# A post-norm ViT layer with a mixture of experts: the last attention group woven between shared tiles, and all sixteen shared tiles ahead of the routed ones

**Trace summary.** How to read it: one execution, slowest core, us unless ns; L and a number is a source line. 1 busy time by engine, 2 the same in 40 slices (tenths; PEclk the granted TensorE clock), 3 DMA queues, 4 the chain that set the end, 5 groups by cost and what they waited for, 6 DMA issues and landing times.

```text
span 513.2 us, 11867 instructions
## 1 busy us (share of the span) xinstructions
PE 429.6 (84%) x3676; PEld 405.3 (79%) x3676; DVE 341.7 (67%) x1071; ACT 285.0 (56%) x707; POOL 267.7 (52%) x383
## 2 busy tenths in 40 slices
PE   4788989999999999895967789988999999999000
PEld 4677989898989899885957689987999999998000
DVE  2926275665756574757666568769878888875891
ACT  1335363544526363633434468797778888887441
POOL 4102131343443526364563617877877888886671
PEclk9898999999999999996977989999999999999755
DMA  8702403134161705049995234522322333301921
GB/s 310 267 3 95 150 33 127 59 96 184 48 232 32 249 32 186 32 138 361 318 350 164 84 105 128 143 78 63 91 83 77 94 95 89 95 29 36 322 97 38
DMA packets 36954, 66.90 MB, mean 130 GB/s; under 512 B 5836, under 2 KB 24074, under 8 KB 36654
## 3 DMA queue, kind: packets, MB, share of 16 engines
q1 hardware_dynamic: 29502, 47.06, 29.6%
q0 software_dynamic: 5280, 11.12, 6.0%
q10 hardware_dynamic: 2112, 7.96, 3.9%
HBM read 45.42 MB, written 23.77 MB: 135 GB/s over the span
## 4 chain that ended last, share of the span: by engine, by line
PE 45%; issue 15%; POOL 14%; DVE 9%; ACT 8%; SPq 5%; DMA 3%; POOLq 0%; ACTq 0%; DVEq 0%
POOL routed L641 7%; PE p_qkv L1320 7%; PE p_o L1355 6%; PE p_qkv L1328 6%; PE p_o L1348 5%; PE p_row L1284 5%; PE p_qkv L1481 4%; PE p_o L1503 3%; ACT kT L754 3%; POOL ve L631 2%; PE p_lg L1370 2%; PE p_scb L1337 2%; DMA wbuf<-in_w_qkv 2%; PE p_row L1437 1%; SPq L503 1%
## 5 line engine op out<-in xcount | busy, mean ns | idle before, releaser
L641 POOL DMA_INDIRECT routed<-ysb,didx x62 | 77.7, 1253 | 15.4 <-issue 13.6
L1503 PE MATMUL p_o<-W,gT 128*128 (+1 forms) x420 | 80.0, 327 | 0.0
L1481 PE MATMUL p_qkv<-W,XH 128*128 (+1 forms) x234 | 75.3, 377 | 0.1
L818 ACT ACTIVATE gT<-p_scb,lnc 128x128 f32<-128x128 f32 x186 | 71.5, 460 | 1.0 <-PE p_scb L1488 1.0
L1320 PE MATMUL p_qkv<-h0hi,wqkv 128*128 128x256 f32 x288 | 60.8, 291 | 10.2 <-issue 6.0
L1503 PEld LDWEIGHTS p_o<-W,gT 128*128 128x128 f32 x420 | 67.1, 191 | 0.0
L1320 PEld LDWEIGHTS p_qkv<-h0hi,wqkv 128*128 128x128 f32 x288 | 49.2, 195 | 11.8 <-issue 11.0
L802 ACT ACTIVATE g<-p_qkv 128x384 f32<-128x384 f32 x78 | 38.4, 492 | 34.0 <-PE p_qkv L1481 33.9
L626 POOL DMA_INDIRECT slots<-acc,idx x48 | 48.8, 1017 | 13.1 <-issue 11.9
L1481 PE MATMUL p_qkv<-W,XL 128*128 (+3 forms) x156 | 54.2, 348 | 0.0
L1320 PE MATMUL p_qkv<-h0lo,wqkv 128*128 128x256 f32 x192 | 51.6, 286 | 0.0
(11 more groups left out here) (174 smaller groups left out, 993.7 us busy)
## 6 DMA issues: line engine op xcount, KB each, us to landing
xg<-slots SPq DMA_DIRECT2D x62, 130.0 KB, 2.1
kept<-W ACTq DMA_DIRECT2D x13, 576.0 KB, 5.8
W<-kept SPq DMA_DIRECT2D x13, 576.0 KB, 8.0
xin<-in_patches SPq DMA_DIRECT2D x16, 384.0 KB, 5.1
w1raw<-in_fc_w SPq DMA_DIRECT2D x16, 384.0 KB, 3.2
W<-in_fc_w SPq DMA_DIRECT2D x16, 288.0 KB, 8.1
ycomb<-routed SPq DMA_DIRECT2D x16, 288.0 KB, 6.2
slots<-in_spare SPq DMA_DIRECT2D x15, 130.0 KB, 2.4
```

The source lines that it names most:

```text
L641: pool.indirect_dma_start(Y, bass.IndirectOffsetOnAxis(ap=didx[i % NDI][:, 0:1], axis=0), ysb[i % NY][:, :], None, bounds_check=TRASH - 1, ...
L818: last = act.activation(gT[n % 2][:, cols], p_g[:, cols], ACT.Identity, bias=b, scale=w)
L1481: mm = pe.matmul(p_h[h_bank(n)], x, m, start=(k == 0), stop=(k == len(terms) - 1))
L1503: mm = pe.matmul(y, gT[n % 2][:, f * P:(f + 1) * P], c[:, f, :], start=(f == 0 and not last_shared), stop=(f == FC - 1))
```

**Timings so far.**

| what | before |
| --- | --- |
| time, median of three | 514.92 us |
| the profiled execution, its span | 515.09 us, 513.2 us |
| TensorE matmul, weight load busy | 429.6 us, 405.3 us |
| VectorE, ScalarE, GpSimd busy | 341.7, 285.0, 267.7 us |
| mean granted clock of TensorE | 0.935 |
| TensorE matmul busy from 230 to 300 us (seven windows of 10 us added) | 52.15 of 70 us |
| first q, k, v matmul starts | 16.88 us |
| last matmul ends, by the chain | 475.70 us |

**Task.**

```python
h = einsum('bnd,de->bne', patches(x), W)                    # 128 images, 16 tokens each, K = 768
q, k, v = h @ w_q, h @ w_k, h @ w_v                         # 12 heads of 64
attn = softmax(q @ k^T / 8)                                 # within one image's 16 tokens
h = _layernorm(h + (attn @ v) @ w_o + b_o)
scores = h @ gate_w + gate_b; scores[:, 0] = -1e9           # 16 experts, expert 0 is shared
topv, topi = top_k(softmax(scores), 3)
combine = scatter(topv at topi); combine[:, 0] += 1
e = gelu(h @ fc1_w[e] + fc1_b[e])                           # width 384, exact gelu
e = (e - mean) * rsqrt(var + 1e-5) * ln_w[e] + ln_b[e]
y = e @ fc2_w[e] + fc2_b[e]
out = _layernorm(h + sum_e combine[:, e] * y[e])
```

**Patch.** The number of shared tiles ahead of the routed ones goes from 12 to 16. In the last group, whole steps of the pipeline are taken apart (`turn_x`, `hidden`, `turn_g`, `outputs`, and their counterparts on the other engines) and put between the calls of attention, router and ranks. The last projections and the last two transposes of normalised rows get PSUM banks of their own (`p_proj`, `p_t1`). The second-layer weights of experts 3 to 7 are loaded once the last embedding has been computed. GpSimd's scatters (`dispatch`) are split and moved. At the start, the split of the q, k, v weights is spread over three engines, and TensorE computes matmuls of zeros whose results nobody reads (`keep_busy`) there and once more in the last group. `qkv` item 0 issues the six products that need only the high part of the rows first. The diff, cut to its core:

```diff
-HEAD = 12
+HEAD = 16
 SEQUENCE = [("s", j) for j in range(HEAD)] + [("r", i) for i in range(NR)] + [("s", j) for j in range(HEAD, NT)]
...
+def pack_upper(eng, w, raw):
+
+    return eng.tensor_tensor(w[:, 1, :], raw[:, 0, :], w[:, 0, :].bitcast(F32), ALU.subtract)
+
+
+def pack_lower(dve, w, raw):
+
+    dve.tensor_tensor(w[0:H, 3, :], raw[0:H, 1, :], w[0:H, 2, :].bitcast(F32), ALU.subtract)
+    return dve.tensor_tensor(w[H:P, 2, :], raw[H:P, 1, :], w[H:P, 3, :].bitcast(F32), ALU.subtract)
...
+        p_proj = [p_o[:, 0:D]] * (NT - 2) + [p_qkv[1][:, 0:D], p_o[:, 0:D]]
+        p_t1 = [p_row[:, :]] * (NG - 2) + [p_qkv[1][:, :], p_o[:, 512:1024]]
...
+            sp.wait_ge(s_e, NG)
+            for e in range(3, 8):
+                load_kept2(e)
             sp.wait_ge(s_qkv, ITEMS * NG)
             sp.wait_ge(s_res, NG)
-            for e in range(3, 8):
+            for e in range(3, 10):
                 load_kept1(e)
-                load_kept2(e)
-            load_kept1(8)
-            load_kept1(9)
             load_kept_biases(0, 3, 10)
             sp.wait_ge(s_av, NT)
             for e in range(8, 13):
                 load_kept2(e)
                 if e >= 10:
                     load_kept1(e)
-            load_kept1(13)
             sp.wait_ge(s_o, NT)
-            for e in (14, 15):
+            for e in range(13, E):
                 load_kept1(e)
-            for e in (13, 14, 15):
                 load_kept2(e)
...
+            pool.wait_ge(s_wraw[0], 16)
+            pool.wait_ge(s_packa, 1)
+            pack_upper(pool, wqkv[:, :, 0:INNER], wraw[0]).then_inc(s_packq, 1)
             pool.wait_ge(s_packl, 3)
+            pool.wait_ge(s_packa, 3)
...
+                if g_ == NG - 2:
+                    dispatch(NG - 3, 0, 2)
                 norm_group(g_)
             weigh_probs(NG - 1, 0)
-            dispatch(NG - 3, 0, 3)
+            dispatch(NG - 3, 2, 3)
             weigh_probs(NG - 1, 1)
             dispatch(NG - 3, 3)
-            step(-1)
-            step(0)
-            step(1)
-            dispatch(NG - 2, 0, 3)
+            deviation(0)
+            dispatch(NG - 2, 0, 2)
+            deviation(1)
+            dispatch(NG - 2, 2, 4)
             norm_group(NG - 1)
-            step(2)
-            dispatch(NG - 2, 3)
+            deviation(2)
+            dispatch(NG - 2, 4)
+            deviation(3)
             step(3)
             expert_low(E - 2)
             step(4)
+            dispatch(NG - 1, 0, 2)
+            step(5)
+            dispatch(NG - 1, 2, 4)
+            step(6)
+            dispatch(NG - 1, 4)
+            step(7)
             expert_low(E - 1)
-            step(5)
-            step(6)
-            dispatch(NG - 1, 0, 2)
-            step(7)
-            dispatch(NG - 1, 2, 4)
-            step(8)
-            dispatch(NG - 1, 4)
-            for it in range(9, NS + 3):
+            for it in range(8, NS + 3):
                 step(it)
                 if it == CONST_AT:
                     pool.wait_ge(s_b2, 16)
...
+                    act.copy(w[H:P, 3, :], wraw[j][H:P, 1, :])
+                act.copy(w[:, 0, :], wraw[j][:, 0, :]).then_inc(s_packa, 1)
+
+            pack_high(0)
             copy_row(0)
             high0(0)
+            pack_high(1)
+            pack_high(2)
...
+            copy_dup(last - 1)
             high1(last - 1)
-            step(-2)
-            step(-1)
+            high(1)
+            act.wait_ge(s_bkept, 32)
+            gelu(0)
             copy_ot(last, 0)
-            step(0)
-            step(1)
+            gelu(1)
             copy_ot(last, 1)
-            step(2)
+            high(2)
+            copy_g(0)
+            gelu(2)
+            high(3)
+            copy_g(1)
+            gelu(3)
+            high(4)
             copy_dup(last)
+            high1(last)
             step(3)
-            high1(last)
             prep(E - 2)
+            double(E - 2)
             step(4)
+            step(5)
+            step(6)
             prep(E - 1)
-            double(E - 2)
-            step(5)
             double(E - 1)
-            for it in range(6, 10):
+            step(7)
+            for it in range(8, NS + 3):
                 step(it)
-            for it in range(10, NS + 3):
-                step(it)
-                if it == 10:
+                if it == 8:
                     act.wait_ge(s_lncp, 1)
                     act.copy(lnc[:, :, :], p_lnc).then_inc(s_lnc, 1)
                 if it == CONST_AT - 4:
...
                 dve.bn_aggr(mv2[:, j, :], st2[:, j, :]).then_inc(s_f, 1)
 
+            dve.memset(idle[:, :], 0.0).then_inc(s_idle, 1)
             for b in range(2):
                 last = dve.memset(XL[b][H:KB, 1, :].bitcast(F32), 1.0)
             r(dve.memset(x1lo[H:KB, 1, :].bitcast(F32), 1.0))
             for j in range(3):
                 w = wqkv[:, :, j * INNER:(j + 1) * INNER]
                 dve.wait_ge(s_wraw[j], 16)
-                pack_high(dve, w, wraw[j]).then_inc(s_packh, 1)
-                if j == 1:
+                last = dve.tensor_copy(w[0:H, 2, :], wraw[j][0:H, 1, :])
+                if j == 0:
+                    last = dve.tensor_copy(w[H:P, 3, :], wraw[j][H:P, 1, :])
+                last.then_inc(s_packh, 1)
+                dve.wait_ge(s_packh, j + 1)
+                if j > 0:
+                    dve.wait_ge(s_packa, j + 1)
+                    pack_upper(dve, w, wraw[j])
+                pack_lower(dve, w, wraw[j]).then_inc(s_packl, 1)
+                if j == 0:
                     low0(0)
...
                 if g_ > 0:
                     route_slots(g_ - 1)
                     route_count(g_ - 1)
+                if g_ == NG - 2:
+                    mask_scores(g_ + 1, 0)
                 add_residual(g_, 1)
                 if g_ > 0:
                     route_shift(g_ - 1)
...
                         route_weights(g_ - 1)
 
             last = NG - 1
-            mask_scores(last, 0)
-            norm_rows(last - 1)
             sum_scores(last, 0)
             mask_scores(last, 1)
+            low(0)
+            norm_rows(last - 1)
+            sum_scores(last, 1)
+            turn_probs(last, 0)
             low1(last - 1)
-            step(-2)
-            turn_probs(last, 0)
-            sum_scores(last, 1)
-            route_weights(last - 2)
-            step(-1)
+            turn_probs(last, 1)
+            low(1)
+            moments(0)
             route_select(last - 1)
-            turn_probs(last, 1)
             route_order(last - 1)
-            step(0)
+            norm(0)
+            route_slots(last - 1)
+            route_count(last - 1)
+            low(2)
+            moments(1)
             add_residual(last, 0)
-            route_slots(last - 1)
-            step(1)
-            route_count(last - 1)
+            norm(1)
+            low(3)
             add_residual(last, 1)
             route_shift(last - 1)
+            moments(2)
             norm_rows(last)
-            step(2)
+            norm(2)
+            low(4)
+            moments(3)
+            route_weights(last - 2)
+            low1(last)
             step(3)
-            low1(last)
             expert_low(E - 2)
-            step(4)
             route_select(last)
             route_order(last)
+            step(4)
             route_count(last)
-            expert_low(E - 1)
+            route_slots(last)
+            table_tiles()
             step(5)
-            route_slots(last)
+            table_first()
             route_shift(last)
             step(6)
-            table_tiles()
+            table_experts()
             step(7)
-            table_first()
-            step(8)
-            table_experts()
...
                 mm.then_inc(s_e, 1)
...
-                turn_rows(acc[:, GT * g_:GT * g_ + GT, :]).then_inc(s_t1, 1)
+                if g_ == NG - 2:
+                    pe.wait_ge(s_qevac, EVACS * NG)
+                if g_ == NG - 1:
+                    pe.wait_ge(s_ot, NT)
+                turn_rows(p_t1[g_], acc[:, GT * g_:GT * g_ + GT, :]).then_inc(s_t1, 1)
 
             def qkv(g_, item):
...
                 need(pe, s_qevac, EVACS * (g_ if item >= 2 else g_ - 1) + done)
                 bank = p_qkv[item % 2]
-                if item < IC:
+                if item == 0:
+                    need(pe, s_hi0, g_ + 1)
+                    pairs = [(j, k, wqkv[:, k if k == 1 else 2 * (k // 2), j * P:(j + 1) * P], h0hi[:, k // 2, :])
+                             for j in range(2) for k in range(3)]
+                    lows = [(j, 2 * k, wqkv[:, 3 * k, j * P:(j + 1) * P], h0lo[:, k, :])
+                            for j in range(2) for k in range(2)]
+                    for j, k, w, x in pairs:
+                        pe.matmul(bank[:, j * GTOK:(j + 1) * GTOK], w, x, start=(j == 0 and k == 0), stop=False,
+                                  skip_group_check=True)
+                    need(pe, s_lo0, g_ + 1)
```

(70 more changed lines are left out.)

**Estimate beforehand.** TensorE was taken to set the pace in attention groups and routed steps, but a chain over all engines from 230 to 300 us. Terms -3 -1 -9 -3 +7 = -9 gave 505.5 us, between 496 and 514.

**Effect.** New time over old: 0.9481, so faster.

The changed kernel takes 487.58 us, median of four runs (487.35 to 489.9), against 514.89 us before: 0.9481 of it, interval 0.9442 to 0.9521. The profiled execution has a span of 485.5 us (before 513.2) and a mean granted clock of 0.959 (before 0.935). TensorE is busy 422.1 us (before 429.6).

The account below looks back on a forecast made before the run.

Parts of the forecast that it names:

- The products of the high part first: q, k, v item 0 in each group: queries begun before the low part is there, -1 us over seven groups.
- The start: Start of the program: ScalarE and GpSimd take copy and subtraction work off VectorE before the first query matmul, -3 us.
- The last group: Transition, 230 to 300 us: own banks and finer weave give back 9 of about 18 us not busy plus lower-clock costs.
- The routed rows: Between routing table and first rows read back: four more shared tiles make the awaited row load early, -3 us.
- The end: After the last routed tile: first addition waits for copy, scatter and first reload, no longer covered by shared tiles, +7 us.
- Sixteen tiles ahead as a whole: Two terms for four more shared tiles in front: routed rows early, -3 us; uncovered end, +7 us.
- The way to the other side: Sixteen tiles in front only lengthen the stalled stage, end costs 10 us, transition gives nothing: 519 us; slower given 0.09.

**Why the prediction had the direction right and the size wrong.**

The forecast was 505.5 us, a gain of 9; the gain is 27.3 us (514.89 to 487.58). The main cause of it is that TensorE's idle time between matmuls shrinks and that its clock then stays up, most of all in the last attention group. A kernel with only the start and the groups ahead of the last one changed took 501.5 us. With the last group changed too (the shared tiles' steps woven call by call between attention, router and ranks, PSUM banks of their own, matmuls of zeros, scatters and reloads moved; 12 shared tiles ahead in both) it took 484.8 us, 16.7 less. In the traces of the two, from group 6's last projection to the first routed tile, TensorE is idle for 8.5 us less and busy for 7.7 us less, at a mean granted clock of 0.97 instead of 0.80; over whole executions the mean clock is 0.954 to 0.965 in four of the one and 0.935 to 0.939 in four of the other. Ahead of the last group the change gives 13.2 us (514.75 to 501.51 us). Sixteen tiles ahead then cost 2.8 us.

- **The products of the high part first: forecast 1 us over seven groups, measured 8.6 as a whole, of which the traces show 5.8.** This is the first step that failed, a term of the sum sized too small. With that reordering alone the kernel took 506.15 us against 514.75. The profile of the kernel before had the price in it: PE idles for 0.86 us in front of that item in seven groups, 6.0 us in all, put down to "issue". The first matmul after the gap starts 0.10 us after VectorE's low part is done, and with the six products moved ahead of that part the gap is gone, so "issue" was a wait without a named releaser. Each of the seven groups gets some 0.7 us shorter, 5.1 us in all, and the first group gives 0.7 more. The rest of the 8.6 us stays open.
- **The transposes of the probabilities ahead of the expert's low part: not in the forecast, measured 4.5 us.** This part of the change was put at nothing. In the kernel with only the high products first, PE waits 2.7 us in six groups for ScalarE's copies in front of the attention, and 1.4 us once for the transposed probabilities. With the start and the transposes changed as well both waits are gone, and from the second embedding to group 6's last projection it takes 187.42 us instead of 191.92.
- **The start: forecast 3 us, measured about 2.5.** The step held. The second embedding starts at 26.13 us instead of 30.32, but the first weights landed 1.03 us earlier in that execution (8.86 against 9.89). From their landing on, it starts after 19.8 us with the high products first alone and after 17.3 us with the start changed too.
- **The last group: forecast 9 us, measured some 16.7.** This is the other step that failed, in its size. From group 6's last projection to the last matmul the changed kernel takes 227.4 us instead of 246.9; that is 19.5 us where the forecast had 12, for this step and the routed rows (next item) together. The mechanism was right: holes in a chain over all engines, filled by finer weaving. The forecast gave back 9 of about 18 us not busy, and 8.5 us of idle time did go. It named the lower clock as a cost but put no number on it, and that is 7.7 us. With the order of calls kept and only the banks shared again, the kernel took 496.97 us instead of 487.58. It has 6.0 us of waits for VectorE to read the shared banks, which replace others, so that TensorE is idle for only 2.0 us more; the same matmuls are busy for 7.1 us more, with the granted clock down to 0.67 and 0.71 in windows where the changed kernel has 1.00. Closing a hole pays twice. The Trainium skill, "PSUM — Partial Sum Buffer", section on bank collisions, tells kernels to guard PSUM by bank and quadrant, not by address. Here the transposes write columns that the reader of the shared bank also reads, so either guard would wait; what the trace shows is the price of the wait, 3.3 us for `x1lo`.
- **The routed rows: forecast 3 us, measured about 3.** The step held, though the row cited for it did not show it: in front of the load of 2.99 us at 322 us TensorE waited 0.35 us. The wait that goes is the one for the first routed rows, 3.1 us at 296.7 us. With 12 tiles ahead of the routed ones and all else changed, TensorE waits 2.4 us for rows and the last matmul ends 4.5 us later, 1.6 of them by a lower clock before the orders of the tiles differ.
- **The end: forecast +7 us, measured +7.1.** The step held. The last routed tile's result is no longer covered: from the last matmul to the end of the span it takes 44.6 us instead of 37.5. GpSimd's first addition starts 6.8 us after the last matmul instead of 0.55, and the one at 451.53 us waits for a load of 5.26 us, where the forecast took 3 for a load.
- **Sixteen tiles ahead as a whole: forecast a loss of 4 (a gain of 3, a cost of 7), measured a loss of 2.6 to 2.8.** With 12 ahead, all else changed, the kernel took 484.81 us. With 16 ahead and nothing else changed, the kernel before took 517.31 us against 514.75. This part of the change works against it.
- **The way to the other side** (the longer front only lengthens the stall, 519 us) did not come about: it is close to the kernel before with sixteen ahead, 517.3 us, and leaves out what the weave does.
- **The earlier reload** shows no effect: with the old order of reloads the span is 485.7 us against 485.5, and the median 489.8 with an interval that overlaps. Weave, banks, zeros and scatters were not all separated. The kernel with the new order and the old banks says that the banks are worth 8.5 to 9.4 us beside that order; what is left of the 16.7 us, 7 to 8 us, the order shares with the matmuls of zeros, the scatters and the reload. The banks without the new order were not run.

**What to carry to other kernels.**

In a stage where an in-order TensorE goes idle, price each hole by its wait and by the slower matmuls behind it: here the two were worth 8.5 and 7.7 us. Look at who still reads the bank, too, when calls are moved: banks of their own for two projections and two transposes were worth 8.5 to 9.4 us, about half of what the rewritten last group gave. A gap that a profile puts down to "issue" should be laid beside the end of the engine that makes the next operand; one of 0.86 us repeated seven times was worth at least 5.1 us in this kernel, and moving six products ahead of four removed it. A wait that is expected to go with another is looked for in the trace after: here one of 2.7 us stayed, and another reordering removed it. Work put behind a scatter-and-reload covers its latency, so moving it to the front has to be priced at both ends.

**What the runs showed of the hardware.**

VectorE's subtraction of a 64 x 768 block took 2.48 us instead of 0.95 while GpSimd subtracted a 128 x 768 block from the same tile. The timelines of the changed kernel's GpSimd and VectorE:

```profile
9.89 1.90 POOL L102 TENSOR_TENSOR wqkv<-wbuf,wqkv 128x768 fp32r<-128x768 f32 x1 [3.48 <-ACT wqkv L853]
```

```profile
10.11 2.48 DVE L107 TENSOR_TENSOR wqkv<-wbuf,wqkv 64x768 fp32r<-64x768 f32 x1
12.61 0.95 DVE L108 TENSOR_TENSOR wqkv<-wbuf,wqkv 64x768 fp32r<-64x768 f32 x1
```

GpSimd ends at 11.79, 1.68 us after VectorE's start, and VectorE's excess is 2.48 - 0.95 = 1.53 us: it got on as if it had done nearly nothing until GpSimd had finished. So the work given to GpSimd at the start (0.96 us on VectorE) saved no VectorE time there. The Trainium skill, "SBUF — State Buffer", section "SBUF: two separate sides", has a rule that fits: a VectorE operation with two SBUF inputs and a GpSimd operation that reads SBUF take turns, one blocking the other for its whole instruction; the trace agrees, with the 1.53 us.

The granted clock follows the holes, but not in every execution. Without the four matmuls of zeros in the last group TensorE waits 2.8 us up to 219.25 us, and the clock is at 0.53 from 219 to 222 us; it comes back to 1.00, and falls again behind a wait of 1.8 us at 236.6 to 238.4, to 0.50 from 240 to 243 us:

```profile
219.00:222.00 3.00, 2.75 (x11) 2.65 (x11) 2.89 (x7) 0.73 (x2) 1.91 (x3) 0.53 1.03 415
...
240.00:243.00 3.00, 3.00 (x11) 2.59 (x10) 2.90 (x11) 1.74 (x6) 1.52 (x3) 0.50 1.05 354
```

With the zeros the changed kernel has 1.00 in both windows, though the second wait is there too, 1.8 us long. The zeros do not always keep the clock up: with them and with 12 tiles ahead it fell to 0.57 from 225 to 228 us, behind the same calls and waits as in the changed kernel, which has 1.00 there. So one trace against another can differ by some 1.6 us through the clock alone. The Trainium skill, "TensorE: Matmul & The Clock Gate", part 1, says that an idle array runs at 1.2 GHz and a busy one at 2.4; the five matmuls of a hidden layer, 1.60 us in the slow stretch and 0.87 in the fast one, agree.
